# Routed gate and up products with the expert's weights stationary: a vision-tower kernel on one core

## What was changed

The two operands of the gate and up products change places. The weights, 128 channels at a time, are stationary, and the 128 slot columns move: 12 groups of five products in place of 3, each 128 columns wide. The result has channels on the partitions, which is the layout that the down products take as their stationary operand, so the hidden transposes, their copy on ScalarE and the tiles `hid_t` go. The slot transposes get a bank of their own (6), except for the first two tiles, and `gate_up` is no longer cut in two.

```diff
-            def hidden_columns(j, n):
-                act.wait_ge(s_ht, j + 1)
-                nc.scalar.copy(hid_t[n][:], ps[:, 6:8, :].rearrange("p a n -> p (a n)")[:, 0:FF].rearrange("p (c n) -> p c n", c=FC)).then_inc(s_hte, 1)
...
-            def slot_columns(j, n):
+            def slot_columns(j, n, bank=6):
                 dve.wait_ge(s_xt, j + 1)
-                moved = ps[:, 3 * n, 0:2 * P].rearrange("p (k n) -> p k n", k=2)
+                moved = ps[:, bank, 0:2 * P].rearrange("p (k n) -> p k n", k=2)
...
-            def slot_transposes(n, loads):
+            def slot_transposes(n, loads, bank=6):
...
-                    ins = nc.tensor.transpose(ps[:, 3 * n, k * P:(k + 1) * P], sx[:, n, k * P:(k + 1) * P], ident[:])
+                    ins = nc.tensor.transpose(ps[:, bank, k * P:(k + 1) * P], sx[:, n, k * P:(k + 1) * P], ident[:])
                 ins.then_inc(s_xt, 1)
 
-            def gate_up(n, e, parts):
-                for q in parts:
-                    for m, (x, k, w) in enumerate(((0, 0, 0), (0, 0, 1), (1, 0, 0), (0, 1, 2), (1, 1, 2))):
-                        at_ = w * ROW + q * PIECE
-                        ins = mm(ps[:, 3 * n + q, :], sx_t[n][:, x, k], ex16[:, bass.ds(e * SPLIT + at_, PIECE)], start=m == 0, stop=m == 4)
-                return ins
-
-            def hidden_transposes(j, n):
+            def gate_up(n, e):
+                for q in range(ROW // P):
+                    for m, (x, k, w) in enumerate(((0, 0, 0), (1, 0, 0), (0, 0, 1), (0, 1, 2), (1, 1, 2))):
+                        at_ = w * ROW + q * P
+                        ins = mm(ps[:, 3 * n + q // 4, q % 4 * P:(q % 4 + 1) * P], ex16[:, bass.ds(e * SPLIT + at_, P)], sx_t[n][:, x, k],
+                                 start=m == 0, stop=m == 4)
+                ins.then_inc(s_rg, 1)
+
+            def down(j, n, e):
                 pe.wait_ge(s_rh, j + 1)
                 pe.wait_ge(s_rye, j + 1)
                 for c in range(FC):
-                    ins = nc.tensor.transpose(ps[:, 6 + c // 4, (c % 4) * P:(c % 4 + 1) * P], hid[:, n, c * P:(c + 1) * P], ident[:])
-                ins.then_inc(s_ht, 1)
-
-            def down(j, n, e):
-                pe.wait_ge(s_hte, j + 1)
-                for c in range(FC):
-                    ins = mm(ps[:, 7, 256:256 + D], hid_t[n][:, c], dn_flat[:, bass.ds(e * (FC * D) + c * D, D)], start=c == 0, stop=c == FC - 1)
+                    ins = mm(ps[:, 7, 256:256 + D], hid[:, n, c * P:(c + 1) * P], dn_flat[:, bass.ds(e * (FC * D) + c * D, D)], start=c == 0, stop=c == FC - 1)
                 ins.then_inc(s_ry, 1)
 
             def routed(j, n, e, e_before, loads):
 
                 pe.wait_ge(s_xte, 2 * j + 2)
-                gate_up(n, e, [0])
-                hidden_transposes(j - 1, 1 - n)
-                gate_up(n, e, [1, 2]).then_inc(s_rg, 1)
+                gate_up(n, e)
                 if loads is not None:
                     slot_transposes(1 - n, loads)
                 down(j - 1, 1 - n, e_before)
```

More of the change, by code:

```diff
@@ L253, in vit_tower @@
         assert o <= xn_at + NT * WIDE * 4
[L255 to L259, removed]
         o = experts_at
@@ L362, in vit_tower @@
         s_rh = sem("routed_hidden_ready")
-        s_ht = sem("routed_hidden_transposed")
-        s_hte = sem("routed_hidden_columns_ready")
         s_ry = sem("routed_out_ready")
@@ L850, in _ @@
             silu(0, 0)
-            hidden_columns(0, 0)
             silu(1, 1)
@@ L855, in _ @@
                 for n in range(2):
-                    hidden_columns(2 * i + n - 1, 1 - n)
                     silu(2 * i + n, n)
                     store(2 * i + n - 1, 1 - n)
-            hidden_columns(SLOT_TILES - 1, 1)
             store(SLOT_TILES - 1, 1)
@@ L1328, in routed_out @@
                 nc.vector.tensor_copy(sy[:, n], ps[:, 7, 256:256 + D]).then_inc(s_rye, 1)
-            slot_columns(0, 0)
+            slot_columns(0, 0, 0)
             hidden_class(CLASS_UNIT, sh_h)
@@ L1333, in _ @@
             shared_out_class(0)
-            slot_columns(1, 1)
+            slot_columns(1, 1, 3)
             routed_hidden(0, 0)
@@ L1696, in routed @@
                 down(j - 1, 1 - n, e_before)
-            slot_transposes(0, 1)
+            slot_transposes(0, 1, 0)
             shared_down(0, B - 1, FC - 1, sh_h)
@@ L1705, in _ @@
             pe.wait_ge(s_xte, 2)
-            gate_up(0, e, [0, 1, 2]).then_inc(s_rg, 1)
+            gate_up(0, e)
             pe.wait_ge(s_ya, B + 2)
-            slot_transposes(1, 1)
+            slot_transposes(1, 1, 3)
             with pe.Fori(0, SLOT_TILES // 2 - 1) as i:
@@ L1717, in _ @@
             shared_gate_up(1, 0, 0, slice(0, SEQ))
-            hidden_transposes(last, 1)
             down(last, 1, e[1])
```

## The program it belongs to

```python
def _swiglu_all(x, gw, uw, dw):
    # x: [T,H]; gw,uw: [E,I,H]; dw: [E,H,I] -> [T,E,H];  H=192, I=768, E=8
    g = jnp.einsum('th,eih->tei', x, gw)
    u = jnp.einsum('th,eih->tei', x, uw)
    h = jax.nn.silu(g) * u
    return jnp.einsum('tei,ehi->teh', h, dw)
...
_, topk_idx = jax.lax.top_k(scores, TOP_K)          # TOP_K = 2
...
routed_all = _swiglu_all(x, routed_gate, routed_up, routed_down)
routed_out = jnp.einsum('teh,te->th', routed_all, combine)
```

## Baseline

| | before |
|---|---|
| median of 3 runs | 854.52 us (854.19 to 855.9) |
| profiled execution | 853.87 us, span 852.1 us |
| PE busy | 783.6 us, 92% of the span, 5344 matmuls |
| PEld (weight loads) busy | 611.9 us, 72%, 5345 loads |
| DVE, ACT, POOL busy | 529.0 us (62%), 411.4 us (48%), 116.4 us (14%) |
| chain of waits that ended last | PE 52%, DVE 26%, ACT 13%, issue 6% |
| routed gate and up (line 1672) | 142.6 us busy, 16% of that chain |
| routed down (line 1685) | 84.7 us busy, 9% of that chain |
| hidden transposes (line 1679) | 3% of that chain |

### Profiler output for the unedited kernel

The page is one execution under the profiler, slowest core; times in us unless marked ns, Lnnn a source line. Parts: engine busy times, 40 slices in busy tenths (PEclk is TensorE's granted clock), DMA queues, the critical chain, the costliest instruction groups (busy, mean ns, idle before and its releaser), DMA issues.

```text
span 852.1 us, 14415 instructions
## 1 busy us (share of the span) xinstructions
PE 783.6 (92%) x5344; PEld 611.9 (72%) x5345; DVE 529.0 (62%) x974; ACT 411.4 (48%) x552; POOL 116.4 (14%) x140
## 2 busy tenths in 40 slices
PE   4998999999998799979997889999999999998998
PEld 4998999899997366667764556676766667665666
DVE  6699999999998598793298653233333333323334
ACT  4889897888877654413434532222223222221221
POOL 0000000000000011122210011135311111017600
PEclk9999999999999899969999999999999999999999
DMA  9560102021111200406990013111111111102300
GB/s 360 171 196 31 62 31 63 32 64 38 55 62 44 60 1 28 196 25 174 279 218 2 1 46 109 37 32 43 32 43 32 38 37 33 36 20 78 90 27 23
DMA packets 25749, 62.81 MB, mean 74 GB/s; under 512 B 4556, under 2 KB 13024, under 8 KB 25584
## 3 DMA queue, kind: packets, MB, share of 16 engines
q1 hardware_dynamic: 15296, 42.50, 16.9%
q0 software_dynamic: 4224, 10.58, 4.4%
q10 hardware_dynamic: 6192, 9.24, 3.0%
HBM read 54.69 MB, written 7.61 MB: 73 GB/s over the span
## 4 chain that ended last, share of the span: by engine, by line
PE 52%; DVE 26%; ACT 13%; issue 6%; DMA 1%; POOL 1%; SPq 0%; DVEq 0%; POOLq 0%; ACTq 0%
PE ps L1672 16%; PE ps L1685 9%; PE ps L1560 7%; PE ps L1575 5%; DVE split L907 5%; ACT split L638 4%; PE ps L1391 4%; ACT feat L629 4%; PE ps L1679 3%; DVE feat L900 3%; PE ps L1507 3%; DVE ex L1241 3%; ACT feat L628 2%; DVE scratch L1087 2%; DVE feat L903 2%
## 5 line engine op out<-in xcount | busy, mean ns | idle before, releaser
L1672 PE MATMUL ps<-ex,sx_t 128*128 x600 | 142.6, 379 | 3.9 <-issue 1.7
L1408 PE MATMUL ps<-w,split 128*128 (+1 forms) x1536 | 130.3, 246 | 9.5 <-DVE split L907 9.5
L1408 PEld LDWEIGHTS ps<-w,split 128*128 128x128 f16 x1536 | 126.1, 98 | 14.4 <-issue 10.9
L1391 PE MATMUL ps<-w_tok_sb,feat 128*128 (+1 forms) x704 | 120.4, 332 | 13.0 <-ACT feat L629 12.7
L1391 PEld LDWEIGHTS ps<-w_tok_sb,feat 128*128 128x128 f32 x704 | 116.9, 194 | 12.8 <-issue 12.8
L1560 PE MATMUL ps<-x,sh 128*128 128x512 f16 (+2 forms) x600 | 117.1, 339 | 0.0
L1315 DVE TENSOR_SCALAR sx_t<-ps 128x256 f16<-128x256 f32 x40 | 17.0, 424 | 152.0 <-PE ps L1665 152.0
L1672 PEld LDWEIGHTS ps<-ex,sx_t 128*128 128x128 f16 x600 | 58.3, 98 | 62.3 <-issue 9.7
L844 ACT COPY hid_t<-ps 128x768 f32<-128x768 f32 x40 | 31.9, 798 | 126.2 <-PE ps L1679 126.2
L1575 PE MATMUL ps<-sh_dn,sh_h 128*128 128x192 f32 x384 | 73.5, 335 | 17.5 <-DVE sh_h L1248 16.7
L1685 PE MATMUL ps<-ex_dn_sb,hid_t 128*128 x480 | 84.7, 326 | 1.0 <-ACT hid_t L844 1.0
(11 more groups left out here) (213 smaller groups left out, 957.4 us busy)
## 6 DMA issues: line engine op xcount, KB each, us to landing
stage<-gu SPq DMA_DIRECT2D x36, 320.0 KB, 3.0
ex_raw<-gu SPq DMA_DIRECT2D x8, 768.0 KB, 22.7
ex_raw<-gu SPq DMA_DIRECT2D x16, 384.0 KB, 24.9
ex_dn_sb<-ex_dn SPq DMA_DIRECT2D x8, 576.0 KB, 8.1
x_sb<-x_t SPq DMA_DIRECT2D x8, 512.0 KB, 9.3
w_tok_sb<-w_tok ACTq DMA_DIRECT2D x1, 4032.0 KB, 17.4
slots_y<-sy ACTq DMA_DIRECT2D x40, 96.0 KB, 1.6
rows_x<-xn POOLq DMA_DIRECT2D x4, 512.0 KB, 7.2
```

The lines of the kernel that those rows point to most:

```text
L1391: ins = mm(ps[:, j, 0:D], feat[slot_][:, which, j * P:(j + 1) * P], flat[:, bass.ds((3 * t + i) * 2 * D + which * D, D)], start=first and ...
L1408: ins = mm(ps[:, j, D:2 * D], split[i - 1][:, low, which, j * P:(j + 1) * P], weights(w_low, which), start=False, stop=last and which == 1 ...
L1672: ins = mm(ps[:, 3 * n + q, :], sx_t[n][:, x, k], ex16[:, bass.ds(e * SPLIT + at_, PIECE)], start=m == 0, stop=m == 4)
```

## On the chip

New time over old: 1.0409, so slower.

The changed kernel takes 890.45 us (median of 4 runs, 889.19 to 891.57) beside 855.21 us for the kernel before on the same chip: a ratio of 1.0409, with a 95% interval of 1.0385 to 1.0434. It is slower by some 35 us, where 836 us were forecast.

A forecast was written before the change was run, and what follows sets the result against it. The prediction took TensorE, working without a gap worth naming, to bound the routed stage. Per tile 0.66 us won against 0.2 us lost made about 20 us over 40 tiles; with 2 us taken for the sequencer, 836 us, range 827 to 858.

The forecast's parts named there:

- A product with its own weight load takes 56 to 57 ns: Gate and up products of 128 columns: loads hide behind products, 56 to 57 ns each, 3.4 us a tile.
- The hidden transposes, 0.66 us a tile, leave the path, and about 20 us are won: Routed stage: six transposes leave TensorE's path, 0.66 us won against 0.2 us lost a tile, about 20 us over 40 tiles.
- Five pairs of load and product and their three register instructions: Sequencer, gate and up groups: 293 ns beside 283 ns of products, up to some 5 us lost, 2 us taken.
- Where down products let the sequencer run ahead, less is lost: Routed stage: the sequencer's lead during down products brings its loss below some 5 us; 2 us taken.
- a gap worth naming: Routed stage: TensorE was taken to work without one, so a tile costs its groups' times from start to start.
- The other side: Gate and up addresses: 36 register instructions of 46 ns unhidden, 46 us lost, near 901 us; slower given 0.16.

## Review

### Why the prediction was wrong

The main cause: TensorE's sequencer, which hands out the instructions and computes the addresses of the weights, and not its array, sets the pace of the routed loop after the change. With the gate and up weights taken at fixed addresses (one expert's for every tile), and all products and weight loads kept, the changed kernel took 839.5 us in place of 890.5. So 51 us hung on the computed addresses, more than the loss of 35 us; without them the change wins 14 us. The clock is no rival: the granted clock was 1.00 of full speed in these stretches, before, after and with fixed addresses.

- **A product with its own weight load takes 56 to 57 ns.** Right. Where products waited for no address they followed each other in 56 ns, 60 of them in 3.35 us. The Trainium skill, page "TensorE: Matmul & The Clock Gate", section "Back-to-back issue gap", has two figures for 128 columns: about 56 ns for the isolated gap and about 81 ns for a sustained stream of loads and products. This case agrees with the first and not with the second, though its products come as a stream: 56 ns over 60 products, each with a load of its own.
- **The hidden transposes, 0.66 us a tile, leave the path, and about 20 us are won.** The direction was right: with fixed addresses the changed kernel beats the one before by 14 us, ratio 0.983 (0.9814 to 0.9847). A tile's gate and up work went from 3.90 us with the transposes to 3.35 us without; 0.55 us in 40 tiles would be 22 us. Some 5 us of that went at the loop's turn, where the down products and the gap take 2.55 us in place of 2.28 us, in 19 turns; that leaves 17 us, of which the medians show 14.
- **Five pairs of load and product and their three register instructions take the sequencer 293 ns, beside 283 ns of products: nearly balanced, 2 us lost.** This is the step that failed, and what failed in it is a size. The sum took each register instruction, which computes one address, at its recorded 46 ns, and added 31 ns for each pair. In the trace of the changed kernel the next register instruction starts 124 ns later, with one pair between them or with two, so a group of five products with its three addresses takes 3 x 124 = 372 ns, 74 ns a product, and a tile's 36 addresses take 4.5 us beside 3.4 us of products. The duration in a record of the sequencer is not the time for which it is taken; the distance between starts is.
- **Where down products let the sequencer run ahead, less is lost.** Half right. A tile for which the sequencer has a lead of 0.9 us runs its first 36 products at 56 ns and then falls to the sequencer's rate, 64 ns on average. But the forecast left out the loop's turn, and took TensorE to work without a gap worth naming. In each turn the sequencer branches and loads three expert numbers, and hands out nothing for 2.8 us. Before the change, products of 216 ns gave it time to reach the branch early, and the turn cost 0.33 us; after it the sequencer comes to the branch late, the turn costs 1.48 us (1.31 us of it a gap on TensorE), and the tile that follows starts without a lead and runs at 76 ns.
- **The other side, that register work isn't hidden, at 901 us.** Named as the strongest rival, with 16%, and it is what happened, though by another sum: it added 46 ns per address to the time of the products, where in fact the sequencer's 124 ns per address took the place of the products' time and the turn took the rest. That its 901 us lie near the 890 us measured is luck.

An estimate of the sequencer's time in one turn of two tiles, added up from these rows, bears the cause out: 72 gate and up addresses and 12 of the down products at 124 ns are 10.4 us, and with 2.8 us at the turn that makes 13.2 us, of the 14.3 us that the turn took. In the kernel before it is 18 and 12 addresses, 3.7 us, and with 2.7 us at the turn 6.5 us of 12.45 us. The trace of the kernel before could have told the price of an address: the six addresses of a tile's down products (line 1685) start some 125 ns apart there, though each is recorded with 46 ns.

```profile
L1685 PEldq FUSED_REGOPS  x6: 46/46/46, 708.3 to 708.9; - x6
```

The prices of the two sequencer costs don't add, as each uses up time in which the other could hide: without the addresses the gap at the turn fell from 1.31 us to 0.43 us. Without the gate and up addresses 51 us come back; with the addresses kept and three expert numbers loaded once before the loop in place of three in each turn, 38 us come back (852.5 us). Either alone brings the kernel to the time before or under it; it takes both to lose 35 us.

That the exchange of the operands is not needed for the loss is shown from the other side: the kernel before, with tokens still stationary, but its products cut into pieces of 128 columns, so that it too had 36 computed addresses a tile, took 897.1 us, and it had nearly the same gap at the turn, 1.17 us (one run). The kernel before with its products of 512 columns left whole, and the 9 addresses a tile made fixed, took 853.4 us beside 853.9, no difference.

What stays open: what the sequencer does in the other 78 of its 124 ns, as no run took a register instruction apart.

### What to carry to other kernels

When a change cuts products into smaller ones, count the distinct computed addresses on the engine, and price each by the distance between the starts of such instructions where they come close together, not by their recorded duration; compare that with the time of the products that they feed. The kernel before the change may hold such a row already. Look also at what the sequencer does at the turn of a loop, and ask which products it had handed out by then: a turn that costs little under long products (0.33 us here) shows up as soon as they get short (1.48 us). Where both bounds are close, have fewer addresses or fewer loads of numbers in the loop before making the products smaller. How to do so with the right expert for every tile is not shown here: the runs without the addresses or the loads left the choice of expert out.

### What the runs showed of the hardware

- On TensorE's sequencer one address computation, recorded with 46 ns, and the next started 124 ns apart, whether one or two pairs of weight load and product went out between them: in the changed kernel, with 36 to a tile, and also in the kernel before, whole or with its products cut into pieces of 128 columns.
- Loading one expert number into a register, with its range check and the arithmetic on it, took 0.75 us from load to load (three loads from 710.5 to 712.0 us in the changed kernel); a turn with three of them and the branch kept the sequencer from handing out work for 2.8 us.
- A weight load of 128 float16 columns, recorded with 98 ns, cost at most some 2 ns behind a product of 128 columns: with fixed addresses pairs followed each other in 56 ns, where a quarter of a product of 512 columns takes 54 ns.
